# Two-layer graph attention on eight cores: earlier half load, centred key groups, and a new order of the queues

**Profiler page.** How to read it: one execution, slowest core, us unless ns; L and a number is a source line. 1 busy time by engine, 2 the same in 40 slices (tenths; PEclk the granted TensorE clock), 3 DMA queues, 4 the chain that set the end, 5 groups by cost and what they waited for, 6 DMA issues and landing times.

```text
span 118.6 us, 3253 instructions; the slowest of 8 cores (117.6 to 118.6 us)
## 1 busy us (share of the span) xinstructions
PE 103.5 (87%) x1038; PEld 87.2 (73%) x1038; DVE 101.1 (85%) x252; ACT 89.2 (75%) x224; POOL 72.0 (61%) x75
## 2 busy tenths in 40 slices
PE   0063989999999999999999769999999999999980
PEld 0042534479999999999999757799999748779970
DVE  0369999999999996799689928999999769999982
ACT  0443999999998999999999979999995584444000
POOL 5027594592940479899991880999999998000000
PEclk9999999999999999999999999999999999999999
DMA  3499989999999999960599714068991004000002
GB/s 68 96 254 321 302 240 308 313 320 321 251 323 278 317 283 253 227 77 8 59 59 122 107 59 44 0 48 57 91 107 21 0 6 44 0 0 6 3 0 88
DMA packets 13556, 16.26 MB, mean 137 GB/s; under 512 B 4963, under 2 KB 11492, under 8 KB 12516
## 3 DMA queue, kind: packets, MB, share of 16 engines
q1 hardware_dynamic: 6576, 12.72, 35.6%
q0 software_dynamic: 6528, 3.15, 28.1%
q10 hardware_dynamic: 436, 0.20, 0.6%
HBM read 18.94 MB, written 0.26 MB: 162 GB/s over the span
## 4 chain that ended last, share of the span: by engine, by line
PE 64%; DVE 11%; ACT 9%; issue 7%; DMA 4%; ACTq 1%; POOL 1%; DVEq 0%; POOLq 0%
PE O L484 14%; PE S L456 9%; PE S L458 9%; PE S L457 9%; PE O L489 7%; PE O L493 6%; PE O L491 6%; ACT wts L616 4%; DMA row_in<-bias 4%; ACT wts L623 3%; DVE rows L730 3%; DVE squares_x L759 1%; DVE mv L699 1%; POOL roots L1043 1%; DVE wts_lo L859 1%
## 5 line engine op out<-in xcount | busy, mean ns | idle before, releaser
L616 ACT ACTIVATE wts<-S,key_scale 128x256 f32<-128x256 f32 (+1 forms) x104 | 46.3, 565 | 9.3 <-PE S L458 6.7
L853 DVE TENSOR_TENSOR wts<-adj,wts 128x1024 f32<-128x1024 f32 x28 | 33.6, 1219 | 4.6 <-ACT wts L623 2.6
L1043 POOL TENSOR_TENSOR roots<-moments,neg_half 128x4 f32<-128x4 f32 (+1 forms) x17 | 20.0, 1202 | 20.0 <-DVE squares_x L759 8.7
L489 PE MATMUL O<-vals,wts 128*128 128x129 f16 x160 | 28.0, 221 | 0.7 <-DVE wts_lo L859 0.7
L456 PE MATMUL S<-q_T,keys 128*128 128x256 f16 (+1 forms) x96 | 27.9, 290 | 0.5 <-ACT wts L616 0.5
L493 PE MATMUL O<-vals,wts_lo 128*128 128x129 f16 x160 | 28.0, 219 | 0.0
L491 PE MATMUL O<-vals,wts 128*128 128x128 f16 x160 | 28.0, 218 | 0.0
L458 PE MATMUL S<-q_T,keys 128*128 128x256 f16 (+1 forms) x96 | 27.9, 290 | 0.0
L457 PE MATMUL S<-q_T,keys 128*128 128x256 f16 (+1 forms) x96 | 27.9, 290 | 0.0
L859 DVE TENSOR_TENSOR wts_lo<-wts 128x1024 f16<-128x1024 f32 x20 | 23.8, 1219 | 0.3
L484 PE MATMUL O<-rows,wts 128*128 128x129 f32 x192 | 23.0, 275 | 0.0
(11 more groups left out here) (92 smaller groups left out, 145.9 us busy)
## 6 DMA issues: line engine op xcount, KB each, us to landing
adj<-adjT SPq DMA_DIRECT2D x8, 1024.0 KB, 20.0
y_rows<-y_keys SPq DMA_DIRECT2D x8, 256.0 KB, 10.8
keys<-yT POOLq DMA_DIRECT2D x16, 128.0 KB, 7.6
rows<-x_keys SPq DMA_DIRECT2D x7, 256.0 KB, 6.0
vals<-y_keys POOLq DMA_DIRECT2D x8, 128.0 KB, 6.0
out<-x_res SPq DMA_DIRECT2D x1, 192.0 KB, 1.9
x_res<-x_own SPq DMA_DIRECT2D x2, 64.0 KB, 2.0
x_res<-x_own ACTq DMA_DIRECT2D x2, 64.0 KB, 3.0
```

The lines of the kernel that those rows point to most:

```text
L489: nc.tensor.matmul(o, high(i)[:, c], v[:, 0, 0:D + 1], start=first and j == 0 and opens_bank(layer, u), stop=False, skip_group_check=True)
L616: last = nc.scalar.activation(e[:, c], S[i % 2][:, c], ACT.Exp if layer else ACT.Tanh, scale=key_scale[layer][:, t0 + j:t0 + j + 1])
L853: nc.vector.tensor_tensor(tiles(wts[i % SLOTS]), a, tiles(e), ALU.mult).then_inc(wts_ready, 1)
L1043: nc.gpsimd.tensor_tensor(out_, in_, neg_half[:, 0:in_.shape[1]], ALU.pow).then_inc(ready, 1)
```

**Timings so far.**

| what | before |
|---|---|
| time, median of 3 runs (lowest to highest) | 120.17 us (119.99 to 120.61) |
| the profiled execution: time, span of the slowest core | 120.18 us, 118.6 us |
| TensorE (PE) busy | 103.5 us, 87% |
| VectorE (DVE) busy | 101.1 us, 85% |
| ScalarE (ACT) busy | 89.2 us, 75% |
| GpSimd (POOL) busy | 72.0 us, 61% |
| chain of waits that ended last | PE 64%, DVE 11%, ACT 9%, issue 7%, DMA 4% |
| granted TensorE clock, mean of the 8 cores' records | 0.998 to 1.000 |

**Reference program.**

```python
# layer 0                                   # LN = layernorm, eps 1e-5
h = relu(LN(x))
A = (h @ h.T) / (|h| |h|.T) * b
A = exp(8 * tanh(A / 8)) * adj
x = x + (A / rowsum(A)) @ h @ W.T + bias
# layer 1
h = relu(LN(x))
P = softmax(l2norm(h) @ l2norm(y).T + (1 - adj) * -1e10)
out = x + 0.5 * (P @ y) + 0.5 * h
```

**Change tried.** The second half of the own rows comes as one load on the SyncE queue, next to the first half's, in place of two loads on two queues. Groups 2 to 5 of x are now only centred, as 0 and 1 were: the factor 1/std goes into the masking product, as a scalar for each tile of keys, and into the column that sums the weights. Group 1 goes over to fp16 keys, so that only group 0 has fp32 ones. The guard of y's squared norm (a max with a small number) moves from GpSimd to VectorE, and the scale by 64² goes into the squares. The four negations of y's keys that ScalarE did go to VectorE. All five orders are new. Cut to its core:

```diff
-CENTRED = (0, 1)
+CENTRED = (0, 1, 2, 3, 4, 5)
+FP32_KEYS = (0,)
...
 TENSOR_AT = dict(
-    scores=[5, 6, 8, 9, 11, 13, 15, 17, 24, 26, 28, 30, 31, 33, 36, 38, 48, 49, 50, 51, 54, 55, 57, 58, 61, 63,
+    scores=[6, 7, 8, 11, 12, 14, 15, 20, 24, 26, 28, 29, 31, 33, 36, 38, 48, 49, 50, 51, 54, 55, 57, 58, 61, 62,
...
-    turn_keys=[1, 4, 7, 10, 12, 20, 23, 25],
-    spread_rows=[0],
-    turn_q0=[2, 3],
+    turn_keys=[1, 4, 5, 9, 10, 16, 22, 25],
+    spread_rows=[3],
+    turn_q0=[0, 2],
...
-    products=[14, 16, 18, 19, 21, 22, 27, 29, 32, 34, 35, 40, 41, 42, 43, 44, 53, 56, 59, 60, 62, 65, 68, 69,
+    products=[13, 17, 18, 19, 21, 23, 27, 30, 32, 34, 35, 40, 41, 42, 43, 44, 52, 56, 59, 60, 63, 64, 67, 68,
...
 SCALAR_AT = dict(
-    negate_yT=[None, None, None, None, 62, 66, 67, 69],
+    negate_yT=[None, None, None, None, None, None, None, None],
...
 VECTOR_AT = dict(
-    mask=[34, 39, 42, 44, 45, 46, 55, 59, 66, 69, 71, 73, 74, 77, 82, 86, 101, 104, 107, 108, 111, 112, 115,
+    mask=[29, 33, 41, 46, 50, 53, 59, 74, 75, 76, 77, 84, 86, 87, 90, 94, 116, 118, 120, 124, 125, 128, 130,
...
-    centre_x=[None, 8, None, None, None, None, None, None],
-    norm_x=[None, None, 22, 23, 31, 43, 47, 48],
+    centre_x=[None, 7, 11, 19, 24, 36, None, None],
+    norm_x=[None, None, None, None, None, None, 49, 51],
...
-    take_rows=[5],
+    take_rows=[16],
...
+    max_y=[39, 64, 78, 102, 104, 110, 127, 137],
...
-    square_1=[83, 99],
-    max_1=[85, 100],
-    make_q1=[91, 102],
+    square_1=[95, 112],
+    max_1=[97, 115],
+    make_q1=[103, 119],
...
 POOL_AT = dict(
-    cast_yT=[12, 13, 14, 16, 17, 18, 28, 34],
+    cast_yT=[0, 4, 9, 10, 15, 18, 20, 33],
...
-    mixed = lambda g: not centred(g) and not split(g)
-    k32 = [g for g in range(NG) if centred(g)]
-    k16 = [g for g in range(NG) if not centred(g)]
+    keys_fp32 = lambda g: g in FP32_KEYS
+    mixed = lambda g: not keys_fp32(g) and not split(g)
+    k32 = [g for g in range(NG) if keys_fp32(g)]
+    k16 = [g for g in range(NG) if not keys_fp32(g)]
...
-            for h in range(2):
-                sp.dma_start(x_res[:, h * HALF, :], x_own[h * HALF]).then_inc(own_in[h], 16)
+            sp.dma_start(x_res[:, 0, :], x_own[0]).then_inc(own_in[0], 16)
+            sp.dma_start(x_res[:, half(1), :], x_own[half(1)].rearrange("t p d -> p t d")).then_inc(own_in[1], 16)
...
-            for h in range(2):
-                act.dma_start(x_res[:, h * HALF + 1, :], x_own[h * HALF + 1]).then_inc(own_in[h], 16)
+            act.dma_start(x_res[:, 1, :], x_own[1]).then_inc(own_in[0], 16)
...
+            def max_y(g):
+                dve.wait_ge(y_summed[g], 1)
+                nc.vector.tensor_scalar(y_ss[:, group(g)], y_ss[:, group(g)], (NORM_EPS * UNIT) ** 2, None,
+                                        ALU.max).then_inc(y_max, 1)
...
             def inv_y(g):
-                pool.wait_ge(y_summed[g], 1)
-                nc.gpsimd.tensor_scalar(y_ss[:, group(g)], y_ss[:, group(g)], NORM_EPS ** 2, UNIT ** 2, ALU.max,
-                                        ALU.mult).then_inc(y_max, 1)
                 pool.wait_ge(y_max, g + 1)
```

More of the change, by code:

```diff
@@ L35 @@
 Y_BY_DMA = (0, 1, 2, 3, 4, 5, 6, 7)
+OWN_FIRST = ()
 WARM_FIRST = 0
@@ L40 @@
 TENSOR_AT = dict(
-    scores=[5, 6, 8, 9, 11, 13, 15, 17, 24, 26, 28, 30, 31, 33, 36, 38, 48, 49, 50, 51, 54, 55, 57, 58, 61, 63,
-        64, 66, 67, 70, 72, 74],
-    turn_keys=[1, 4, 7, 10, 12, 20, 23, 25],
-    spread_rows=[0],
-    turn_q0=[2, 3],
+    scores=[6, 7, 8, 11, 12, 14, 15, 20, 24, 26, 28, 29, 31, 33, 36, 38, 48, 49, 50, 51, 54, 55, 57, 58, 61, 62,
+        65, 66, 69, 71, 73, 74],
+    turn_keys=[1, 4, 5, 9, 10, 16, 22, 25],
+    spread_rows=[3],
+    turn_q0=[0, 2],
     turn_att=[37, 46],
     project=[39, 47],
-    turn_q1=[45, 52],
-    products=[14, 16, 18, 19, 21, 22, 27, 29, 32, 34, 35, 40, 41, 42, 43, 44, 53, 56, 59, 60, 62, 65, 68, 69,
-        71, 73, 75, 76, 77, 78, 79, 80],
+    turn_q1=[45, 53],
+    products=[13, 17, 18, 19, 21, 23, 27, 30, 32, 34, 35, 40, 41, 42, 43, 44, 52, 56, 59, 60, 63, 64, 67, 68,
+        70, 72, 75, 76, 77, 78, 79, 80],
     keep_warm=[None, None, None, None],
@@ L54 @@
 SCALAR_AT = dict(
-    weights=[12, 13, 16, 17, 21, 22, 25, 35, 39, 40, 42, 45, 46, 49, 53, 55, 70, 71, 72, 74, 76, 77, 79, 80, 82,
-        83, 84, 85, 86, 87, 88, 89],
-    exps=[15, 18, 23, 24, 26, 28, 29, 37, 41, 43, 44, 47, 48, 51, 54, 56, None, None, None, None, None, None,
+    weights=[13, 15, 16, 20, 21, 23, 25, 34, 38, 39, 41, 44, 45, 48, 52, 54, 67, 68, 69, 70, 73, 74, 76, 77, 78,
+        79, 80, 81, 82, 83, 84, 85],
+    exps=[14, 17, 22, 24, 26, 30, 31, 36, 40, 42, 43, 46, 47, 50, 53, 55, None, None, None, None, None, None,
@@ L58 @@
         None, None, None, None, None, None, None, None, None, None],
     rectify_x=[None, None, None, None, None, None, None, None],
-    split_x=[None, None, None, None, None, None, 33, 34],
+    split_x=[None, None, None, None, None, None, 29, 33],
     square_x=[None, None, None, None, None, None, None, None],
-    copy_keys=[4, 8, 14, 19, 20, 32, 36, 38],
+    copy_keys=[5, 9, 10, 18, 19, 27, 35, 37],
     square_own=[0, None],
     make_q0=[1, None],
-    copy_q0=[2, 5],
+    copy_q0=[4, 6],
@@ L66 @@
     split_q0=[3, 7],
     split_yT=[None, None, None, None, None, None, None, None],
-    negate_yT=[None, None, None, None, 62, 66, 67, 69],
[L69 to L74, removed]
+    negate_yT=[None, None, None, None, None, None, None, None],
+    split_y=[2, 11, 12, 57, 58, 59, 60, 66],
+    square_y=[8, 28, 32, 56, 61, 65, 72, 75],
+    copy_att=[49, 62],
@@ L75 @@
+    copy_att_T=[51, 64],
+    split_q1=[63, 71],
+    store=[None, 86],
 )
 VECTOR_AT = dict(
-    mask=[34, 39, 42, 44, 45, 46, 55, 59, 66, 69, 71, 73, 74, 77, 82, 86, 101, 104, 107, 108, 111, 112, 115,
[L79 to L83, removed]
@@ L84 @@
-    var_x=[4, 10, 15, 19, 21, 28, 30, 41],
+    mask=[29, 33, 41, 46, 50, 53, 59, 74, 75, 76, 77, 84, 86, 87, 90, 94, 116, 118, 120, 124, 125, 128, 130,
+        132, 133, 134, 139, 143, 144, 147, 148, 150],
+    low=[None, None, None, None, None, None, None, None, None, 79, 81, None, None, None, 93, 96, 117, 122, 123,
+        126, 129, 131, 135, 136, 140, 141, 142, 145, 146, 149, 151, 152],
+    stats_own=[0, 2],
+    stats_x=[None, 5, 8, 14, 22, 27, 30, 43],
+    var_x=[4, 12, 13, 17, 34, 35, 44, 47],
@@ L85 @@
     shift_x=[None, None, None, None, None, None, None, None],
-    centre_own=[2, 3],
-    centre_x=[None, 8, None, None, None, None, None, None],
-    norm_x=[None, None, 22, 23, 31, 43, 47, 48],
+    centre_own=[1, 3],
+    centre_x=[None, 7, 11, 19, 24, 36, None, None],
+    norm_x=[None, None, None, None, None, None, 49, 51],
     square_own=[None, 6],
-    square_x=[None, 11, 24, 29, 40, 52, 54, 57],
-    ones_x=[16, 38, None, None, None, None, None, None],
-    low_keys=[None, None, 27, 35, 36, 50, None, None],
@@ L93 @@
-    low_x=[None, None, None, None, None, None, 51, 53],
-    scale_x=[14, 26, 32, 33, 49, 56, 58, 65],
-    take_rows=[5],
+    square_x=[None, 10, 26, 28, 37, 55, 57, 61],
+    ones_x=[15, 40, 42, 48, 66, 68, None, None],
+    low_keys=[None, 23, 25, 32, 45, 56, None, None],
+    low_x=[None, None, None, None, None, None, 52, 58],
+    scale_x=[18, 20, 31, 38, 54, 60, 63, 73],
+    take_rows=[16],
     make_q0=[None, 9],
-    low_q0=[17],
+    low_q0=[21],
     square_y=[None, None, None, None, None, None, None, None],
+    max_y=[39, 64, 78, 102, 104, 110, 127, 137],
@@ L99 @@
     low_yT=[None, None, None, None, None, None, None, None],
-    negate_yT=[60, 62, 63, 67, None, None, None, None],
+    negate_yT=[65, 67, 71, 72, 80, 82, 83, 114],
     low_y=[None, None, None, None, None, None, None, None],
[L102 to L107, removed]
-    square_1=[83, 99],
-    max_1=[85, 100],
-    make_q1=[91, 102],
-    low_q1=[93, 105],
-    half_1=[134, 135],
@@ L113 @@
-    base_1=[137, 138],
-    finish=[139, 140],
+    negate_y=[62, 69, 70, 98, 99, 100, 101, 138],
+    sum_1=[85, 105],
+    residual=[88, 107],
+    stats_1=[89, 108],
+    var_1=[91, 109],
+    centre_1=[92, 111],
+    square_1=[95, 112],
+    max_1=[97, 115],
+    make_q1=[103, 119],
+    low_q1=[106, 121],
+    half_1=[113, 154],
+    base_1=[153, 155],
+    finish=[156, 157],
 )
 POOL_AT = dict(
-    rstd_x=[2, 3, 4, 5, 7, 10, 11, 15],
-    inv_own=[0, 1],
-    inv_x=[None, 6, 8, 9, 19, 20, 21, 22],
@@ L121 @@
-    cast_yT=[12, 13, 14, 16, 17, 18, 28, 34],
-    add_yT=[23, 24, 31, 32, 38, 46, 48, 51],
-    add_y=[29, 30, 33, 41, 43, 44, 45, 47],
-    inv_y=[25, 26, 27, 36, 37, 49, 50, 52],
+    rstd_x=[3, 6, 7, 8, 13, 14, 16, 17],
+    inv_own=[1, 2],
+    inv_x=[None, 5, 11, 12, 19, 21, 22, 23],
+    cast_yT=[0, 4, 9, 10, 15, 18, 20, 33],
+    add_yT=[24, 25, 34, 38, 39, 47, 49, 50],
+    add_y=[26, 27, 28, 40, 41, 43, 48, 52],
+    inv_y=[29, 30, 31, 36, 37, 45, 46, 51],
```

(30 more changed lines are left out.)

**Outcome.** Change in run time: +4.2%.

The kernel became slower: 125.35 us median of 5 runs (124.76 to 125.84) against 120.23 us (119.99 to 120.61), a ratio of 1.042 (95% interval 1.039 to 1.045). The traced run lost the clock on four cores; in the four runs without a trace one to three cores show 0.986, with spans of 122.3 to 123.8 us, and the others 120.7 to 122.8 us.

What follows compares the result with a forecast made beforehand. TensorE was taken to set the end, with VectorE the bound before its first products at 25.55 us. A lead of about 1.3 us, partly lost to added VectorE work, left about 0.9 us gain: 119.3 us, range 117.9 to 120.8.

Steps and rivals of the forecast that it cites:

- neither holds layer 1, where TensorE is dense: Layer 1: ScalarE, relieved of four negations, and GpSimd, of eight guards, do not limit it; no size given.
- First products of layer 0 2.5 us earlier, as VectorE prepares less: Ahead of the first mask: centring groups 2, 3, 4 saves VectorE 1.9 us; first products some 2.5 us earlier.
- A lead of 1.3 us behind them, of which 0.9 us stays: Layer 0: about 1.3 us lead after a step of scores; half or more lost between 30 and 60 us; gain about 0.9.
- the centred groups' masks: VectorE, layer 0: two operations of 0.744 us or four smaller for one of 1.219; eight steps, 2.2 us more.
- Layer 1's first query, behind the last low part of layer 0 in VectorE's queue, "a few tenths": Layer change: the first half's query stands behind layer 0's last low part on VectorE, which may cost a few tenths.
- The rival to the other side: VectorE's added 4 to 5 us stall TensorE beyond the lead; layer change 0.5 us later: 121.2 us; chance of slower 0.23.

**Why the prediction was wrong.**

The prediction was a gain of 0.9 us, to 119.3 us. The kernel lost 4.2%, to 125.35 us.

**The step that failed: "ScalarE is relieved of four negations and GpSimd of eight guards, but neither holds layer 1, where TensorE is dense."** GpSimd does hold layer 1. The guard of y's norms (a max with a small number, ahead of their inverse root) was taken from GpSimd to a late place in VectorE's full queue, and GpSimd issues its own operations in a fixed order. The root of y's group 6 waited 5.45 us for its guard, then lasted 6.39 us, and the transfer that completes the keys of group 5 (the add) stood behind it until 92.93 us. TensorE ran dry at 94.50 us, waited 2.7 us, and on four cores then worked at a granted clock of 0.50, which cost the slowest 1.7 us more. That is the main cause: with the guard put back on GpSimd and all else of the change left in, the kernel took 120.67 us, 0.96% over the kernel before on the same chip, in place of 4.2%. Two partial undoings say what in the move costs. With the adds put ahead of the root TensorE's wait and the low clock went (121.79 us, ratio 1.019), and with the guard of group 6 alone five places earlier in VectorE's queue they went too (122.11 us, 1.021). In both, the root of group 7, still behind a late guard, lasted 11.15 us, on three and on six cores, and held ScalarE for 3.6 us there. So in this kernel the hole needs both the late guard and the add's place behind the root. In the kernel before, the new order of adds and roots alone took 119.53 us in one run, but 129 to 130 us in three runs of which there is no trace, so that the order is harmless by itself is not shown.

What is left with the guard back, 0.96% where a gain was forecast, is not explained in full. Its largest part that a trace shows is the later first query of layer 1, told below.

How the error was made: that TensorE was dense in the kernel before was read as slack everywhere else. In that kernel one guard on GpSimd already lasted 7.84 us in layer 1 (within 84.4 to 93.4 us on all cores). It cost nothing there because the adds of groups 5 and 6 had gone out ahead of it. The new order put them behind, and the full edit of GpSimd's table has it: the add of group 5 moves from beat 46 to 47, and the root of group 6 from 50 to 46.

**First products of layer 0 2.5 us earlier, as VectorE prepares less: the mechanism right, the size less.** Slowest core against slowest they began 1.7 us earlier (25.55 to 23.85 us), and over the 8 cores 1.2 us on the mean (24.7 to 23.5 us). VectorE then waited for data that it had not waited for before: up to 1.7 us for rows of x and, on six cores, 0.7 to 1.4 us for the first adj.

**A lead of 1.3 us behind them, of which 0.9 us stays: wrong, almost nothing stayed.** With the guard back on GpSimd, layer 0's last sums were copied at 68.1 us on the mean of the cores, where the kernel before had 68.2 us, and at 69.1 against 69.0 us on the slowest. The term that was too large is the 2.5 us: in that kernel the first products began 1.1 us earlier on the slowest core and 1.7 us on the mean, and the step of scores that was then still to do takes 1.3 us (six matmuls of 0.216 us). TensorE was busy for all of 24 to 60 us on that slowest core, so late masks did not stall it there; on the others it was busy for 35.3 to 36.0 of the 36 us. What the centred groups' masks, which take two operations for one, cost was not measured by itself. With the scores begun 1.2 us sooner, by a reordering of TensorE's first turns, layer 0 ended 0.7 us later, so the start of the scores alone isn't the limit.

**Layer 1's first query, behind the last low part of layer 0 in VectorE's queue, "a few tenths": the right sign, 0.7 us, and GpSimd had a part in it.** The query's copy came 0.29 us behind layer 0's last sums before, and 0.99 us after; with the guard back on GpSimd it was 1.04 us. In the kernel after VectorE had the query's squared length ready at 67.74 us, but GpSimd was still issuing transfers and began its inverse root at 68.09 us, and VectorE waited 0.66 us for it:

```profile
63.61 3.27 POOL L1059 TENSOR_TENSOR rstd<-var,neg_half 128x2 f32<-128x2 f32 x1 [9.08 <-DVE var L899]
...
67.44 1.01 POOL L1078 DMA_DIRECT2D keys<-yT  x1
68.09 1.11 POOL L1059 TENSOR_TENSOR q_len<-sq_len_own,neg_half 128x2 f32<-128x2 f32 x1
...
69.31 0.48 DVE L929 TENSOR_SCALAR q_f<-c,q_len 128x128 f32<-128x128 f32 x2 [0.66 <-POOL q_len L1059]
```

**The rival to the other side** expected 121.2 us from late masks in layer 0 and 0.5 us at the layer change. The slow side came true, but by another mechanism: the hole in layer 1, which it does not have.

The two long roots of this account ended 0.9 us after a gap of VectorE: the one of 6.39 us at 92.97 us, after a gap of 0.12 us that began at 92.11 us, and one of 11.15 us at 108.29 us, after one that began at 107.40 us. By the Trainium skill (SBUF — State Buffer, SBUF: two separate sides) a VectorE instruction with two SBUF inputs and a GpSimd instruction that reads SBUF exclude each other: the one that starts first has the shared ports "for the whole instruction". The traces agree in that VectorE's masks and low parts, which have two SBUF inputs, ran up to those gaps. They differ in the length: the root of 6.39 us lay across five VectorE operations of 1.2 us, and the one of 11.15 us across nine, not one. The measurement decides. That VectorE held these roots is argued from their ends; no run here shows it by itself.

**What to carry to other kernels.**

An operation moved off a less busy engine onto a full one gets its place in that queue as its new release time; look up what stands behind its consumer in the consumer's queue, not only what the consumer feeds. Issue transfers ahead of small operations that may be late when they do not need them: with the adds alone put ahead, the loss fell from 4.2% to 1.9%. Price a hole in TensorE's work with the clock that may follow it: here 2.7 us of wait brought 1.7 us more on the slowest core.

**What the runs showed of the hardware.**

The same GpSimd root on 128x4 numbers took 1.02 us with VectorE idle, 1.8 us commonly with VectorE full, and 6.4 or 11.15 us in some places. For one place in the queue the time was the same on all 8 cores to 0.02 us (6.38 to 6.39 us in the kernel after), or took one of two values (2.07 or 11.15 us for group 7, where the guard of group 6 or the adds had been moved). On two cores of the run with the guard of group 6 earlier, it began 0.04 us after VectorE's mask each time and yet lasted 2.07 us on one and 11.15 us on the other. What decides stays open. A hole of 2.4 to 2.7 us in TensorE's work lowered the granted clock on four cores and left it on the four others.
